# Constant matmuls, a second bank for the values, and gates and a cast moved to GpSimd, in a gated cross-attention block with routed experts

## The diff under test

- In steps 1 to 4, eight matmuls of a constant tile into the bank of the weighted values, ahead of the output projection.
- Values of batches 1 to 3 go to the second half of ps_out instead of ps_q; ScalarE copies them after the weight casts of the step, not before; TensorE waits for that copy just before the output projection.
- W1's high part is cast by GpSimd, in front of its subtractions.
- The gates: VectorE writes the probability times tanh(g1) per row, one DMA stores it to HBM (gate_rows), and GpSimd gathers each slot's 128 gates by the row index. The matmuls, the splits in three f16 parts and the table are gone. Rows in x1_rows are stored in another order, so VectorE turns a stored index into an output index by bit operations.
- GpSimd drains after scatters 8, 15 and 20, and gathers once from row 0 ahead of routing. The variance is kept in place of a copy. After b1's matmuls 12 constant matmuls instead of 14.

```diff
+WARM_STEPS = 5
+DRAINS = (8, 15, 20)
-            return ps_pt[:, 0:D] if b == 0 else ps_q[:, D:2 * D]
+            return ps_pt[:, 0:D] if b == 0 else ps_out[:, D:2 * D]
...
             def split_low(t, odd):
 
+                pool.wait_ge(w1_scaled, t + 1)
+                wait_past(pool, w1_lo_made, t)
+                pool.tensor_copy(w_part(t, odd, 0), w_raw(t, odd, 0)).then_inc(w1_hi_made, 1)
                 pool.wait_ge(w1_hi_made, t + 1)
...
+            pool.indirect_dma_start(residual[:, AHEAD, :], None, x1_dram,
+                                    bass.IndirectOffsetOnAxis(ap=idx_in[:, 0:1], axis=0)
+                                    ).then_inc(first_gathered, 16)
+            pool.wait_ge(first_gathered, 16)
             pool.wait_ge(idx_ready, 2)
...
+            def gather_gate(g):
+                wait_past(pool, gate_gathered[g % AHEAD], g // AHEAD * 16)
+                pool.indirect_dma_start(gate_p[:, g:g + 1], None, gate_dram,
+                                        bass.IndirectOffsetOnAxis(ap=idx_in[:, g:g + 1], axis=0)
+                                        ).then_inc(gate_gathered[g % AHEAD], 16)
...
                 if a + AHEAD < SLOTS:
                     gather(a + AHEAD)
+                    gather_gate(a + AHEAD)
...
+                if a in DRAINS:
+                    pool.drain()
...
-                act.wait_ge(w1_scaled, t + 1)
-                wait_past(act, w1_lo_made, t)
-                nc.scalar.activation(w_part(t, odd, 0), w_raw(t, odd, 0), ACT.Copy).then_inc(w1_hi_made, 1)
...
-                if 0 <= i < B - 1:
-                    values(i + 1)
                 if i == 1:
                     deviations(3, slice(FIRST, TILES))
                     load_exp()
                 if tile(i):
                     split_high(i, odd)
+                if 0 <= i < B - 1:
+                    values(i + 1)
...
-                    nc.vector.tensor_copy(var2[:, bass.ds(i - 1, 1)], mv[:, 1:2]).then_inc(var_kept, 1)
...
-            nc.vector.tensor_scalar(idx_out[:, :], ps_table[:, 0:SLOTS], float(NONE), None, ALU.add
+            link(route, nc.vector.tensor_scalar(idx_all[:, :], ps_table[:, 0:SLOTS], float(NONE), None, ALU.add))
+            nc.vector.tensor_scalar(idx_low[:, :], idx_all[:, :], LOW, 7, ALU.bitwise_and, ALU.logical_shift_left
+                                    ).then_inc(idx_split, 1)
+            nc.vector.tensor_scalar(idx_all[:, :], idx_all[:, :], SHIFT, None, ALU.logical_shift_right
+                                    ).then_inc(idx_split, 1)
+            dve.wait_ge(idx_split, 2)
+            nc.vector.tensor_tensor(idx_out[:, :], idx_all[:, :], idx_low[:, :], ALU.bitwise_or
                                     ).then_inc(idx_ready, 1)
...
-            def gates_of_slots():
...
+            nc.vector.tensor_scalar(prob[:, :], prob[:, :], tanh_g[:, 1:2], 1.0 / (WSC * WSC), ALU.mult, ALU.mult
+                                    ).then_inc(prob_ready, 1)
...
-                    if i < B:
-                        pe.wait_ge(v_ready, i + 1)
...
-                if i == 1:
-                    pe.wait_ge(bo_ready, 1)
+                if 0 < i < WARM_STEPS:
+                    keep_warm(8, warm[:, 0:D], ps_pv)
                 if tile(i - 1):
                     pe.wait_ge(copied_o, i)
+                    if i < B:
+                        pe.wait_ge(v_ready, i + 1)
...
-                    pe.wait_ge(q_copied, (i + 3) * DC)
+                    if i == 0:
+                        pe.wait_ge(bo_ready, 1)
+                    else:
+                        pe.wait_ge(x1_made, i)
                     make_values(i + 1)
...
-                if a == 1:
-
-                    pe.wait_ge(ppicks_ready, 3)
-                    pe.wait_ge(b1_ready, 1)
-                    for t in range(TILES):
-                        mm = pe.matmul(ps_gates, pick_b[:, t, :], picked[:, 1:4, t, :],
-                                       start=(t == 0), stop=(t == TILES - 1))
-                    mm.then_inc(ptable_made, 1)
```

More of the change, by code:

```diff
@@ L55 @@
 PLACE = 4 * F
+SHIFT = 4
+LOW = (TILES - 1) | NONE
 MAGIC = 12582912.0
@@ L83, in flamingo_block @@
     x1_dram = nc.dram_tensor("x1_rows", (N, D), F32, kind="Internal").ap()
+    gate_dram = nc.dram_tensor("gate_rows", (N, 1), F32, kind="Internal").ap()
     with ExitStack() as stack:
@@ L174, in flamingo_block @@
         mv = small[:, 0:2]
-        var2 = sb("var2", [P, TILES])
+        x1_mv = sb("x1_mv", [P, TILES, 2])
         tail = stage[:, SLOTS * D + SLOTS * P // 2:]
@@ L198, in flamingo_block @@
         pick_b = work_b[:, :].bitcast(F16).rearrange("p (t n) -> p t n", t=TILES)
-        picked = v_blk[:, :, :, :].rearrange("p b j n -> p (b j n)").bitcast(F16)[:, 0:TILES * 4 * EVEN].rearrange(
-            "p (n t a) -> p n t a", t=TILES, n=4)
+        picked = v_blk[:, :, :, :].rearrange("p b j n -> p (b j n)").bitcast(F16)[:, 0:TILES * EVEN].rearrange(
+            "p (t a) -> p t a", t=TILES)
         xt3 = xt_pair[:, :, :, :].rearrange("p i c t -> p (i c t)").bitcast(F16).rearrange(
             "p (n s c t) -> p n s c t", n=2, s=2, c=DC)
-        p_parts = sb("p_parts", [P, 3, TILES, 2], F16)
-        table = sb("table", [P, 3, EVEN])
         idx_out = sb("idx_out", [P, SLOTS], I32)
         idx_in = sb("idx_in", [P, SLOTS], I32)
-        gate_p = sb("gate_p", [P, EVEN])
+        idx_all = sb("idx_all", [P, SLOTS], I32)
+        idx_low = sb("idx_low", [P, SLOTS], I32)
+        gate_p = sb("gate_p", [P, SLOTS])
         b12_f = sb("b12_f", [BROWS, BCH])
@@ L240, in flamingo_block @@
         ps_table = ps_out[:, 0:SLOTS]
-        ps_gates = ps_q[:, 0:3 * EVEN].rearrange("p (n a) -> p n a", n=3)
         ps_b1 = ps_q[:, 0:FC * SLOTS]
@@ L320, in flamingo_block @@
         xc_ready = sem("xc_ready")
-        var_kept = sem("var_kept")
         x1_stored = sem("x1_stored")
@@ L334, in flamingo_block @@
         idx_ready = sem("idx_ready")
-        ppicks_ready = sem("ppicks_ready")
-        ptable_made = sem("ptable_made")
-        gate_p_ready = sem("gate_p_ready")
+        prob_ready = sem("prob_ready")
+        prob_stored = sem("prob_stored")
+        gate_gathered = [sem(f"gate_gathered{n}") for n in range(AHEAD)]
+        idx_zeroed = sem("idx_zeroed")
+        first_gathered = sem("first_gathered")
+        idx_split = sem("idx_split")
         gathered = [sem(f"gathered{n}") for n in range(AHEAD)]
@@ L435, in store_rows @@
                 sp.wait_ge(x1_made, t + 1)
-                sp.dma_start(x1_dram[bass.ds(t * P, P), :], x1_now[:, :]).then_inc(x1_stored, 16)
+                sp.dma_start(x1_dram.rearrange("(p t) d -> p t d", t=TILES)[:, t, :], x1_now[:, :]
+                             ).then_inc(x1_stored, 16)
             sp.wait_ge(wq_loaded, 16)
@@ L461, in _ @@
             sp.wait_ge(x1_stored, 16 * TILES)
+            sp.wait_ge(prob_ready, 1)
+            sp.dma_start(gate_dram.rearrange("(p t) n -> p (t n)", t=TILES), prob[:, :]).then_inc(prob_stored, 16)
+            sp.wait_ge(prob_stored, 16)
         @block.gpsimd
@@ L545, in _ @@
             last_row = pool.to_reg(N - 1)
+            pool.wait_ge(x1_stored, 16)
+            pool.wait_ge(idx_zeroed, 1)
+            pool.wait_ge(xb_ready, TILES)
+            pool.wait_ge(x1_made, TILES)
+            pool.indirect_dma_start(residual[:, AHEAD, :], None, x1_dram,
+                                    bass.IndirectOffsetOnAxis(ap=idx_in[:, 0:1], axis=0)
+                                    ).then_inc(first_gathered, 16)
+            pool.wait_ge(first_gathered, 16)
             pool.wait_ge(idx_ready, 2)
@@ L553, in gather @@
                                         ).then_inc(gathered[g % AHEAD], 16)
+            def gather_gate(g):
[3 more added lines that the diff above has]
+                                        ).then_inc(gate_gathered[g % AHEAD], 16)
             for g in range(AHEAD):
                 gather(g)
+            pool.wait_ge(prob_stored, 16)
+            for g in range(AHEAD):
+                gather_gate(g)
             for a in range(SLOTS):
@@ L750, in _ @@
             nc.vector.memset(ones, 1.0).then_inc(ones_ready, 1)
+            nc.vector.memset(idx_in[:, :], 0.0).then_inc(idx_zeroed, 1)
             nc.vector.memset(onehot[:, TILES, :], 0.0).then_inc(prep, 1)
@@ L872, in step @@
                 if tile(i - 1):
-                    nc.vector.bn_aggr(mv[:, :], stats[:, :]).then_inc(x1_aggr, 1)
+                    nc.vector.bn_aggr(x1_mv[:, i - 1, :], stats[:, :]).then_inc(x1_aggr, 1)
                     if tile(i - 2):
@@ L876, in step @@
                     dve.wait_ge(x1_aggr, i)
-                    nc.vector.tensor_scalar(xc[:, :], x1_now[:, :], mv[:, 0:1],
+                    nc.vector.tensor_scalar(xc[:, :], x1_now[:, :], x1_mv[:, i - 1, 0:1],
                                             None, ALU.subtract).then_inc(xc_ready, 1)
-                    nc.vector.tensor_copy(var2[:, bass.ds(i - 1, 1)], mv[:, 1:2]).then_inc(var_kept, 1)
```

(28 more changed lines are left out.)

## The computation

```
x1 = x + tanh(g0) * Attn(LN(x), ctx)      # x: 4 x 512 x 256 f32, 64 keys, 16 heads of 16
n  = LN(x1)                               # 2048 rows of 256
p, e = max, argmax of softmax(n @ w_gate + b_gate)     # 8 experts
y  = relu(n @ W1[e] + b1[e]) @ W2[e] + b2[e]           # 256 -> 1024 -> 256
out = x1 + tanh(g1) * y * p
```

## Where the time went without the edit

| | before |
|---|---|
| time, median of 3 | 304.33 us (300.89 to 308.13) |
| profiled execution | 303.53 us, span 301.5 us, mean granted clock 0.968 |
| TensorE busy | 274.3 us (91%) |
| VectorE busy | 227.4 us (75%) |
| ScalarE busy | 187.7 us (62%) |
| GpSimd busy | 131.9 us (44%) |
| chain that ended last | TensorE 70%, VectorE 15%, ScalarE 6%, issue 5% |
| GpSimd, one subtraction of W1's low part, 128x256 (four a tile) | 0.73 and 0.76 us |
| GpSimd, idle before scatters, waiting for VectorE | 88.2 us |

### One profiled run, no edit

The page is one execution under the profiler, slowest core; times in us unless marked ns, Lnnn a source line. Parts: engine busy times, 40 slices in busy tenths (PEclk is TensorE's granted clock), DMA queues, the critical chain, the costliest instruction groups (busy, mean ns, idle before and its releaser), DMA issues.

```text
span 301.5 us, 7909 instructions
## 1 busy us (share of the span) xinstructions
PE 274.3 (91%) x2774; PEld 241.8 (80%) x2774; DVE 227.4 (75%) x532; ACT 187.7 (62%) x447; POOL 131.9 (44%) x154
## 2 busy tenths in 40 slices
PE   6897969799999999999758979999999999999990
PEld 3785848689888888877426969999999999999990
DVE  4797654899999999987766988777777777777630
ACT  2387395999998889998504636456456456456430
POOL 4047132677787687769133024324234225233121
PEclk9999578999999999999989999999999999999998
DMA  6966624345464444400002011111111211112000
GB/s 173 334 214 208 231 68 157 97 153 170 147 221 165 159 159 159 160 33 17 21 20 67 2 36 42 53 38 46 54 31 45 54 39 47 35 39 54 16 2 0
DMA packets 20052, 28.38 MB, mean 94 GB/s; under 512 B 2717, under 2 KB 16671, under 8 KB 20016
## 3 DMA queue, kind: packets, MB, share of 16 engines
q1 hardware_dynamic: 17504, 22.50, 22.7%
q0 software_dynamic: 2240, 5.12, 5.8%
q10 hardware_dynamic: 272, 0.26, 0.3%
HBM read 23.68 MB, written 5.11 MB: 95 GB/s over the span
## 4 chain that ended last, share of the span: by engine, by line
PE 70%; DVE 15%; ACT 6%; issue 5%; DMA 1%; POOL 1%; SPq 0%; DVEq 0%; POOLq 0%; ACTq 0%
PE ps L1227 8%; PE ps L1335 6%; PE ps L1338 6%; PE ps L1336 6%; PE ps L1368 6%; PE ps L1370 6%; PE ps L1369 6%; PE ps L1196 4%; PE ps L1204 4%; PE ps L1149 4%; PE ps L1180 3%; DVE weights_odd L830 2%; PE ps L1238 2%; DVE row_max L838 2%; PE ps L1314 2%
## 5 line engine op out<-in xcount | busy, mean ns | idle before, releaser
L562 POOL DMA_INDIRECT out<-weights_even,idx_out x23 | 23.4, 1017 | 88.2 <-DVE weights_even L1086 88.2
L714 ACT ACTIVATE w_qo<-ps,stage 128x128 f32<-128x128 f32 x184 | 52.5, 372 | 14.8 <-PE ps L1338 14.8
L1335 PE MATMUL ps<-xt_pair,weights_even 128*128 128x128 f16 x184 | 40.3, 219 | 2.0 <-DVE xt_pair L1067 2.0
L1336 PE MATMUL ps<-xt_pair,weights_even 128*128 128x128 f16 x184 | 40.3, 219 | 0.0
L1335 PE MATMUL ps<-xt_pair,weights_odd 128*128 128x128 f16 x184 | 40.3, 219 | 0.0
L1336 PE MATMUL ps<-xt_pair,weights_odd 128*128 128x128 f16 x184 | 40.3, 219 | 0.0
L1338 PE MATMUL ps<-xt_pair,weights_even 128*128 128x128 f16 x184 | 40.3, 219 | 0.0
L1338 PE MATMUL ps<-xt_pair,weights_odd 128*128 128x128 f16 x184 | 40.3, 219 | 0.0
L1032 DVE CAST work_a<-w_qo 128x512 f16<-128x512 f32 x46 | 20.2, 439 | 21.6 <-DVE stats L1040 12.4
L1034 DVE TENSOR_TENSOR work_c<-w_qo,work_a 128x512 f16<-128x512 f32 x46 | 32.3, 703 | 1.6
L1227 PE MATMUL ps<-v_blk,work_c 128*128 128x34 f32 x256 | 32.7, 285 | 0.0
(11 more groups left out here) (191 smaller groups left out, 787.6 us busy)
## 6 DMA issues: line engine op xcount, KB each, us to landing
weights_odd<-w SPq DMA_DIRECT2D x16, 512.0 KB, 4.1
weights_even<-w SPq DMA_DIRECT2D x16, 512.0 KB, 4.3
x_rows<-x_now SPq DMA_DIRECT2D x16, 128.0 KB, 1.7
stage<-x SPq DMA_DIRECT2D x3, 512.0 KB, 7.3
stage<-x SPq DMA_DIRECT2D x2, 256.0 KB, 5.2
stage<-x_rows,idx_in POOLq DMA_INDIRECT x23, 2.8
out<-weights_even,idx_out POOLq DMA_INDIRECT x23, 2.5
work_a<-ctx ACTq DMA_DIRECT2D x1, 256.0 KB, 2.9
```

What stands on the lines that cost most here:

```text
L562: pool.indirect_dma_start(out, bass.IndirectOffsetOnAxis(ap=idx_out[:, a:a + 1], axis=0), y_rows[a % 2], None, bounds_check=last_row, oob_ ...
L714: ins = nc.scalar.activation(h_full[:, cols], ps_h[1 - odd][:, cols], ACT.Relu, bias=b1_slots[:, f, bass.ds(a + 1, 1)])
L1335: pe.matmul(o, w_hi, x_hi[:, c, :], start=(c == 0), stop=False)
L1336: pe.matmul(o, w_hi, x_lo[:, c, :], start=False, stop=False)
```

## Expected

The prediction took early steps to be bound by TensorE's low clock and gaps ahead of the output projection, later ones by TensorE itself. It summed 6 + 1 + 2.5 - 0.7 to about 8 us, hence 296 us (290 to 302).

## Timing with the edit

New time over old: 0.9649, so faster.

| | before | changed |
|---|---|---|
| time, median | 304.42 us (300.89 to 308.13) | 292.68 us (291.52 to 293.60) |
| ratio, 95% interval | | 0.9649 (0.9556 to 0.9743), faster |
| span of the profiled execution | 301.5 us | 289.7 us |
| mean granted clock | 0.968 | 0.992 |

What follows compares the result with a forecast made beforehand.

Steps and rivals of the forecast that it cites:

- The early steps: Attention loop, steps 1 to 3: ScalarE earlier plus a higher clock, less what the constant matmuls take back; net 6 us.
- ScalarE's order and its lighter queue: Values in another bank and after the casts, one cast gone: ScalarE about 4 us earlier in step 2, 2 in 1 and 3.
- The gap of some 3 us that it left in step 2: TensorE's gap in step 2 remaining because ScalarE's table loads stay; constant matmuls fill part of it.
- The cast: W1's high part, 1.06 us on ScalarE ahead of its copy of attn_t; taking it off helps ScalarE come earlier.
- The steps from 5 on: Attention loop from step 5: gain of at most 1 us, as TensorE is full there.
- The gates: Slots: dropping the gate matmuls gains 2.5 us.
- the three terms that were named: Gates: 0.9 us wait on VectorE, 0.7 us of matmuls, about 1 us of the following slot.
- The index arithmetic: Ahead of the first gather: four operations instead of one cost 0.7 us.
- The drains should hide in its idle time: GpSimd: its 23 more gathers and its drains should hide in its idle time.
- The case for "not faster": Loop paced by GpSimd, cast about 2.8 us a tile, or by slowed VectorE; 306 us; slower 0.09, within 2% 0.31.
- the clock's term: Early steps: a higher clock returns 2 us more, of which the constant matmuls take back some.

## Looking back

### Why the prediction was right in direction and range, and where it was not

The forecast was 296 us (290 to 302), a gain of 8 us; the kernel took 292.68 us, a gain of 11.7. The largest single part of the gain is that TensorE keeps its full clock in steps 1 and 2 of the attention loop: the mean granted clock from 30 to 50 us went from 0.67 to 1.00. That is worth 4 to 5 us. With the cast of W1's high part alone put back on ScalarE, TensorE's idle gap ahead of step 2's output projection grew from 1.45 to 2.54 us, a stretch at half clock followed it, and the kernel took 297.62 us; with that gap filled by 20 constant matmuls more, and the cast still on ScalarE, it took 293.67 us. The other parts, read from the two traces, are some 3 us more in the early steps (the 7.9 won there less the 4.6 that constant matmuls alone won in the kernel before), which ScalarE's shorter queue may account for, though no run shows that, 2.5 us where the gate matmuls were, and 1.8 us net by the drains and the shorter end. Below, lead is how much earlier the same work starts in the changed kernel.

- **The early steps: 6 us said, 7.9 measured, and the split was wrong.** The prediction gave ScalarE's order and its lighter queue 4 us in step 2 and 2 us in steps 1 and 3, and the clock 2 us less what the constant matmuls take back; to reach its 6 us they have to take back all of it. It treated the clock as a by-product. The kernel before with constant matmuls alone held a clock of 1.00, ran from step 1's output projection to step 5's in 35.5 us instead of 40.1, and had a median of 299.87 us beside 303.67 (the changed kernel took 33.7 us for that stretch). The order and bank of the values, to which it gave a part, were worth nothing at a full clock: with them put back the time was 292.46 us. The prediction took the late copy of attn_t in step 2 for the work queued ahead of it on ScalarE; but ScalarE had stood idle for 3.60 us ahead of the value copies, waiting for TensorE, which made the values at half clock. The gap of some 3 us that it left in step 2 was 2.3 us, 1.45 of it idle. And 30 to 50 us, which it called steps 1 to 3, is steps 1 and 2: step 3's projection starts at 54.84 us, in a stretch at a clock of 1.00.
- **The cast: its price was seen, its lever not.** Taking 1.06 us a tile off ScalarE is worth by itself about 1 us or nothing (293.67 against 292.68 us, with executions that overlap), and 5 us where it makes a gap short enough for the clock to stay.
- **The low clock follows gaps, and gaps cost twice.** In the kernel before, the clock fell from 1.00 to 0.50, that is from 2.4 to 1.2 GHz, behind gaps of 1.94 and 2.94 us. The Trainium skill, "TensorE: Matmul & The Clock Gate", section "HAM oscillation — how this bites in real kernels", tells of a kernel with waits for DMA between its bursts of matmuls, which put the engine back to half clock again and again; both of these stretches agree with it, with a wait for ScalarE in place of one for DMA. The length of one gap does not decide it alone: with the constant matmuls left out, TensorE kept its full clock behind a gap of 1.95 us and lost it behind the next one, of 2.32 us, in the profiled execution, of 298.48 us. The median of that kernel was still 293.27 us, so what the eight constant matmuls a step are worth beside the cast stays open.
- **The steps from 5 on: at most 1 us said, 0.3 us measured** (lead of 7.88 us at step 5, 8.15 us at routing). TensorE is full there, busy for 19.64 of 20 us from 70 to 90 us.
- **The gates: 2.5 us said, 2.5 us measured,** from 7.50 us of lead at the first expert matmul to 10.01 at the fifth scatter. In the kernel before this stretch holds the three terms that were named: TensorE waits 0.92 us for VectorE ahead of the gate matmuls, works 0.69 us on them, and waits 0.89 us for VectorE in the slot behind. No run put the gate matmuls back.
- **The index arithmetic: 0.7 us lost was said, 0.65 us was lost** between routing's first rank matmul and the first expert matmul; that the two agree is partly luck. The arithmetic itself takes 0.50 us more (0.77 instead of 0.27), the first gather then starts another 0.46 us later for a reason that stays open, and 0.31 us comes back before the first expert matmul.
- **"The drains should hide in its idle time" was wrong, both ways.** They hold gathers back, 4.1 us behind the first, and TensorE loses 1.9 us between slots 4 and 22; and 3.7 us fall off the end. Without the drains the kernel took 296.02 us: from slot 4's scatter to the last it then needs 97.41 us, as the kernel before, instead of 99.28. So the 23 more gathers do hide in the slots, but they show at the end: from the start of the last scatter on it took 8.4 us without the drains, 6.4 in the kernel before and 2.7 with the drains. The drains and the end, not in the sum at all, are +1.8 us net against the kernel before.
- **The case for "not faster" did not come:** it held GpSimd's cast to be as slow as its subtractions, 2.8 us a tile. It took 1.04 us (128x1024, f32 to f16), and VectorE's subtraction of W2's low part went only from 1.65 and 1.70 us to 1.71 beside it.

The terms of the sum, 6 + 1 + 2.5 - 0.7, make 8.8 us and not 8. From there to the 11.8 us of span it is 1.9 us more in the early steps, 0.7 us less in the later ones, and 1.8 us for the drains and the end. In the early steps the clock's term was too low and that for ScalarE's queue too high, so that their sum came out nearer than either. In ledger form the 11.8 us are 7.9 in steps up to 5, 0.3 to routing, -0.65 in routing, 2.5 for the gates, -1.9 and +3.7 for drains in the slots and at the end.

### What to carry to other kernels

When a window's mean clock is low, first ask which gap stands ahead of it, and price that gap at itself plus the work behind it at half speed; a microsecond of another engine's work can decide it. Filling such a gap with work whose result nobody uses is the cheap test whether the clock or the queue is to blame. Look at the stretch behind the last useful instruction as well: with many indirect DMAs from GpSimd it can be several microseconds, and a drain where GpSimd idles may pay for it ahead of time.

### What the runs showed of the hardware that was not expected

Time behind indirect DMAs: the kernel before, with 46 of them, has 301.5 - 295.1 = 6.4 us from the start of the last scatter to the end of the span; the changed kernel without its drains, with 70, has 8.4 us; and with the drains, with 2 since the last, 2.7 us. That is about (8.4 - 2.7) / 68 = 0.08 us for each DMA since the last drain. In the loop the first drain, behind 36 DMAs, held GpSimd 4.1 us, the second, behind 21, held it 2.6 us, 0.11 and 0.13 us each. The third, behind 11, cost nothing: the scatter behind it starts 5.42 us after the one ahead of it with and without the drain, as it waits for VectorE anyway. What GpSimd does in that time the traces do not show.

The same kernel does not meet the low clock in every execution: single executions of the kernel before ran at mean clocks from 0.953 (306.14 us) to 0.991 (298.46 us). Even at 0.991 it is 6.9 us above the changed kernel's 291.52 us at 0.992; about that much of the change is not the clock, which leaves 4 to 5 us of the 11.7 for it.
